# Sorted experts of a ViT tower: from six pairs of 128-token tiles to nine units of two 64-token tiles on column tiles, with eight weight places

## Chip, cores and metric

One core of one Trainium2 chip. The metric is the device time of one launch in microseconds. All data are 32-bit floats. Matrix work runs on TensorE (PE in the profile; its weight loads are PEld), the rest on VectorE (DVE), ScalarE (ACT) and GpSimd (POOL). Direct transfers are issued by SyncE, whose instruction queue the profile calls SPq; indirect ones (scatter, gather) are issued by POOL.

## What is computed

A small vision tower on 16 images of 96x96: patch embedding to 592 tokens (16 images x 37) of 192 features, then four blocks with layer norms and residuals: an attention with a mixture of experts, a two-expert feed-forward of eight experts, a second attention, and a soft mixture over 64 slots. The change is in the first mixture:

```
gates = softmax(xt @ Wg + bg);  top1 = argmax(gates)
for e in range(8):
    h = gelu(xt @ W1[e] + b1[e])      # 192 -> 768
    y = h @ W2[e] + b2[e]             # 768 -> 192
    out = where(top1 == e, y, out)
```

## The kernel before, in words

Each engine has its own program, written out by hand, and waits on semaphores; nothing reorders it. The first mixture computes each token for its own expert only. DVE counts the tokens per expert and gives each token a row (`place`) in a DRAM buffer `xsorted`, in which every expert begins at a multiple of RT = 128 rows; `tile_expert` names the expert of each of the NRT = 12 tiles of 128 rows (L1088 to L1110). POOL scatters the 592 token rows into `xsorted` with six indirect DMAs (L1534). SP then loads the tiles and the weights of their experts: W1 of one expert (96 partitions x 2 x 768, 576 KB, `w1_load`) with one row of b1 behind it, and W2 (128 partitions x 6 x 192, 576 KB, `w2_load`).

Two tiles are in flight, as a pair, with two buffers for each of W1, W2, input and result. For a pair PE runs, in this order (`tile_pair`, L702): the up matmuls of both tiles (8 of 384 columns), twelve transposes of the hidden values (L718) with the next pair's four input transposes (L699) between, and the down matmuls of both (12 of 192 columns). Each 32-bit matmul has two records in the profile. ACT applies the layer norm's scale and shift to the transposed input (L1385), the Gelu (L1393) and half of the copies out of PSUM (L1397); DVE does the other half (L1128) and copies the result (L1133). SP's loop (L430) waits for each buffer to come free and loads the next pair. After the last store of `ysorted`, POOL gathers the results with six indirect DMAs (L1540), DVE adds them (L1155), and the feed-forward block begins (L746, L763).

The last block, the soft mixture, streams the weights of 64 slots (75 MB) through two large buffers, `fc1` and `fc2`, with two places each. In the kernel before, the first group of slots (four 1,152 KB and eight 576 KB transfers, L416 to L418) is loaded into place 0 before the experts' tiles are known; the experts' buffers are cut out of place 1, which is filled only after the feed-forward block (L456). SP's queue is one: a transfer stands behind all that SP issued before.

## Time and profile before

| | us |
|---|---|
| three runs | 493.28, 496.93, 496.36 (median 496.36) |
| profiled execution | 493.54, its span 491.5 |
| scatter's first issue to its landing | 69.93 to 83.05 |
| input load of the first pair to the last result's store | 83.07 to 157.36 |
| gathers and sums, to the feed-forward's first transposes | 159.95 to 175.65 |
| soft mixture's groups, DMA busy all the time | 337 to 482 |
| DMA bytes | 104.21 MB |

A row of the chain of waits gives start, duration, engine, tile and line of a piece of the work that ended last; a piece named DMA lasts from issue to landing. A row of the timeline gives start, time in all, engine, line, operation, out<-in, shapes, count, and in brackets the idle time before and what ended it. Ends of matmuls are modelled.

### The profile page before, as it was taken

The page shows a single profiled execution, that of the slowest core. Times are in us where ns is not written, and L with a number is a line of the kernel's source. Part 1 is how long each engine was busy: PE and PEld are TensorE (multiplying, and loading weights), DVE is VectorE, ACT ScalarE, POOL GpSimd, SP SyncE. Part 2 cuts the span into 40 slices and gives each one's busy share as a digit, 9 for nine tenths or more (in the row PEclk, how much of TensorE's full clock was granted, in tenths as well). Part 3 has the DMA queues.
Part 4 walks back from the last instruction along what each step waited for, and adds up shares of the span by engine and source line. Part 5 has one row for each costly group of instructions (what it writes and reads, how often), then busy time and mean ns, then how long its engine had stood idle before and what let it go on. Part 6 is the DMA issues. An engine that isn't in the chain of part 4 may idle for free.

```text
span 491.5 us, 7810 instructions
## 1 busy us (share of the span) xinstructions
PE 363.5 (74%) x2820; PEld 260.4 (53%) x2820; DVE 153.8 (31%) x421; ACT 121.8 (25%) x268; POOL 88.3 (18%) x168
## 2 busy tenths in 40 slices
PE   3944451999997067999939988487999968585665
PEld 2733440677775046877726667354665635262433
DVE  2268641011112234433483674761011001010001
ACT  3120200644432025232201455223122202020110
POOL 2051124000000610000024650403131301030000
PEclk9977556799999558999986999857999989798979
DMA  7239984778893101133054000812999999999992
GB/s 222 43 81 272 419 325 112 206 216 235 228 240 109 37 3 33 55 89 88 25 212 174 0 2 2 339 47 65 407 411 416 411 416 413 414 416 412 418 407 63
DMA packets 45815, 104.21 MB, mean 212 GB/s; under 512 B 8486, under 2 KB 29206, under 8 KB 42210
## 3 DMA queue, kind: packets, MB, share of 16 engines
q1 hardware_dynamic: 44258, 103.00, 59.0%
q0 software_dynamic: 1536, 0.93, 0.9%
q8 instruction: 13, 0.21, 0.2%
q14 instruction: 8, 0.07, 0.0%
HBM read 100.63 MB, written 3.27 MB: 211 GB/s over the span
## 4 chain that ended last, share of the span: by engine, by line
PE 41%; SPq 26%; DMA 9%; DVE 9%; issue 5%; POOL 4%; ACT 3%; POOLq 0%; ACTq 0%; DVEq 0%
PE ps L517 36%; SPq L271 25%; DMA fc<-in_L_ffn_fc_weight 3%; DMA fc<-xsorted 3%; POOL xsorted L1534 1%; POOL t L1540 1%; PE ps L526 1%; POOL rs L1486 1%; DMA slsc<-in_L_ffn_scale 1%; PE ps L718 1%; SPq L300 1%; DMA t<-ysorted,place 1%; DMA xsorted<-t,place 1%; PE ps L699 1%; PE ps L746 1%
## 5 line engine op out<-in xcount | busy, mean ns | idle before, releaser
L517 PE MATMUL ps<-fc 128*111 128x192 f32 (+5 forms) x544 | 116.6, 381 | 4.3 <-DVE shared L1187 2.9
L517 PEld LDWEIGHTS ps<-fc 128*111 128x111 f32 (+5 forms) x544 | 85.6, 182 | 29.8 <-issue 6.5
L517 PE MATMUL ps<-fc,shared 128*32 128x192 f32 (+3 forms) x1280 | 80.2, 396 | 28.5 <-DMA fc<-in_L_ffn_fc_weight 23.1
L517 PEld LDWEIGHTS ps<-fc,shared 128*32 128x32 f32 (+2 forms) x1280 | 42.6, 117 | 62.8 <-issue 44.9
L1466 ACT ACTIVATE shared<-ps 128x384 f32<-128x384 f32 x16 | 7.0, 488 | 109.6 <-PE ps L517 109.6
L1285 DVE COPY shared<-ps 128x333 f32<-128x333 f32 x8 | 4.0, 506 | 91.2 <-PE ps L875 91.2
L526 PE MATMUL ps<-cst,t 111*96 111x111 f32 x48 | 10.3, 396 | 29.8 <-DVE t L950 25.7
L1145 DVE SCALAR_TENSOR_TENSOR a<-ps,shared,a 111x192 f32<-111x192 f32 x48 | 20.1, 418 | 33.6 <-PE ps L517 33.4
L1485 POOL TENSOR_SCALAR ve<-mv 111x3 f32<-111x3 f32 x14 | 2.8, 199 | 141.5 <-DVE mv L938 140.8
L1575 POOL TENSOR_TENSOR shared<-shared,cst 111x128 f32<-111x128 f32 x48 | 17.6, 402 | 49.3 <-PE ps L875 49.3
L517 PE MATMUL ps<-xT,fc 64*128 64x296 f32 x192 | 26.4, 422 | 0.0
L526 PEld LDWEIGHTS ps<-cst,t 111*96 111x96 f32 x48 | 7.6, 188 | 32.4 <-DVE t L950 27.4
L1432 ACT ACTIVATE fc<-ps,shared 128x296 f32<-128x296 f32 x32 | 14.4, 505 | 36.1 <-PE ps L517 36.1
L1540 POOL DMA_INDIRECT t<-ysorted,place x6 | 8.2, 1375 | 81.7 <-DMA ysorted<-fc 80.1
L1128 DVE COPY fc<-ps 128x384 f32<-128x384 f32 x12 | 6.7, 558 | 51.2 <-PE ps L718 51.1
L517 PEld LDWEIGHTS ps<-xT,fc 64*128 64x128 f32 x192 | 19.0, 197 | 5.9 <-issue 1.9
L517 PE MATMUL ps<-shared,xT 96*111 96x192 f32 (+2 forms) x96 | 20.2, 364 | 2.0 <-ACT xT L1310 1.6
L1505 POOL TENSOR_TENSOR fc<-fc,cst 96x222 f32<-96x222 f32 x32 | 19.1, 629 | 12.4 <-PE ps L517 6.4
L1568 POOL TENSOR_TENSOR shared<-shared,cst 128x128 f32<-128x128 f32 x24 | 8.9, 399 | 63.0 <-PE ps L517 44.4
L517 PEld LDWEIGHTS ps<-shared,xT 96*111 96x111 f32 x96 | 18.2, 228 | 3.7 <-issue 2.1
L1393 ACT ACTIVATE fc<-ps 128x384 f32<-128x384 f32 x24 | 11.8, 492 | 32.2 <-PE ps L517 32.2
L517 PE MATMUL ps<-fb,cst 128*128 128x384 f32 (+1 forms) x48 | 17.8, 482 | 0.0
(215 smaller groups left out, 451.0 us busy)
## 6 DMA issues: line engine op xcount, KB each, us to landing
fc<-in_L_ffn_fc_weight SPq DMA_DIRECT2D x64, 576.0 KB, 18.6
fc<-in_L_ffn_fc_weight SPq DMA_DIRECT2D x28, 1152.0 KB, 17.8
fc<-in_L_attn_W SPq DMA_DIRECT2D x24, 576.0 KB, 4.8
fc<-in_L_ffn_down_w SPq DMA_DIRECT2D x16, 192.0 KB, 3.2
fc<-in_L_ffn_fc_weight SPq DMA_DIRECT2D x2, 1536.0 KB, 8.3
fc<-in_x SPq DMA_DIRECT2D x4, 432.0 KB, 7.1
fc<-in_L_ffn_up_w SPq DMA_DIRECT2D x8, 192.0 KB, 2.4
fc<-in_L_ffn_fc_weight SPq DMA_DIRECT2D x2, 768.0 KB, 11.7
```

Of the source, the lines that this page charges most:

```text
L271: eng.dma_start(dst, src).then_inc(sem(name), 16)
L517: return pe.matmul(o, l, r, start=start, stop=stop, **k)
L526: ins = pe.transpose(ps[0:KH, j, 256 * c + TR * i:256 * c + TR * i + TR], src[:, tt, KH * c:KH * c + KH], idn[0:TR, 0:TR])
L1128: dve.tensor_copy(hk[:, u, 3:6, :].rearrange("p m n -> p (m n)"), ps[:, 5 + 2 * u, 0:384])\
L1145: dve.scalar_tensor_tensor(out=a[:, tt, :], in0=ps[0:TR, 4 + tt % 2, 0:D], scalar=gcol[:, u, tt:tt + 1], in1=a[:, tt, :], op0=ALU.mult, op ...
L1393: act.activation(hs[:, u, 384 * n:384 * n + 384], ps[:, 2 * u + n, 0:384], ACT.Gelu)\
L1432: act.activation(zT[u][:, q // 2, NH * (q % 2):NH * (q % 2) + NH], ps[:, q, 0:NH], ACT.Gelu, bias=downb[:, u, q // 2:q // 2 + 1]).then_inc ...
L1466: act.activation(hid[:, 384 * n:384 * n + 384], ps[:, n, 0:384], ACT.Gelu).then_inc(sem("hid"), 1)
L1505: ins = pool.tensor_tensor(kblk[:, j % 2, c, i, :].rearrange("p (x n) -> p x n", x=HH), bcast(kT[:, c, S * b:S * b + S], 1, HH), bcast(con ...
L1540: pool.indirect_dma_start(t[0:n, tt, :], None, ysorted, bass.IndirectOffsetOnAxis(ap=place[0:n, tt:tt + 1], axis=0))\
L1568: ins = pool.tensor_tensor(yg[:, u, c].rearrange("p q (two b) -> p q two b", two=2), bcast(ycmp[:, c, bass.ds(g * QP, QP), :], 2, 2), bcas ...
L1575: ins = pool.tensor_tensor(xe[:, tt], bcast(comb[:, tt, bass.ds(g * GS, GS)], 2, B), bcast(const("bmask", TR)[:, B * tt:B * tt + B], 1, GS ...
```

## The change

- Tiles become 64 rows (RT): 18 tiles in 9 units of two. A unit's two tiles, which can have two experts, lie side by side: 128 rows of `xs`, transposed together; the up and down matmuls of tile 0 write PSUM partitions 0 to 63, those of tile 1 partitions 64 to 127, in turns (`up`, `down`).
- Weights have RING = 8 places, three each in place 0 of `fc1` and of `fc2` and two in the old spot. W2 is read as `(p m)`, one run of 4,608 bytes per partition (before: six of 768), and the hidden values are transposed with a stride of 6.
- SP loads units 0 and 1 as soon as `tile_expert` is there, waits for the scatter, loads all nine units' inputs in two transfers, then units 2 and 3, then unit p + 4 as unit p frees its places. Loops are written out. `xsorted`'s zeros come in one transfer; `level` and `tile` tables moved to `ld_order`.
- PE interleaves units: transposes of unit p's hidden values, inputs of p + 2, up of p + 1, down of p.
- The first group of slots is loaded after all six gathers have landed.

Removed lines that the printed kernel shows are left out here.

```diff
-RT = 128
-NRT = (NTOK + NE * (RT - 1)) // RT
+RT = 64
+UNITS = ((NTOK + NE * (RT - 1)) // RT + 1) // 2
+NRT = 2 * UNITS
+UR = 2 * RT
+RING = 8
 LEVELS = -(-NTOK // RT)
...
-        w1r = carve(0, KH + 1, 2 * 2 * FF).rearrange("p (u k f) -> p u k f", u=2, k=2)
-        w2r = carve(0, 128, 2 * FT * D).rearrange("p (u m d) -> p u m d", u=2, m=FT)
+        WSET = 2 * FF + FT * D
+        spare = carve(0, 128, 2 * WSET)
+        wset = [fc1[:, 0, WSET * i:WSET * i + WSET] for i in range(3)]
+        wset += [fc2[:, 0, WSET * i:WSET * i + WSET] for i in range(3)]
+        wset += [spare[:, WSET * i:WSET * i + WSET] for i in range(RING - 6)]
+        w1r = [s[0:KH + 1, 0:2 * FF].rearrange("p (k f) -> p k f", k=2) for s in wset]
+        w2r = [s[:, 2 * FF:].rearrange("p (m d) -> p m d", m=FT) for s in wset]
...
-        xs = carve(1, RT, 2 * D).rearrange("p (u d) -> p u d", u=2)
+        xs = carve(1, UR, UNITS * D).rearrange("p (u d) -> p u d", u=UNITS)
+        hs = carve(1, UR, FF)
...
-        w2d = w["L0_attn_W2"].rearrange("e (m p) d -> e p m d", m=FT)
+        w2d = w["L0_attn_W2"].rearrange("e (p m) d -> e p m d", m=FT)
...
+        def w1_load(sp, i, e):
+            s = i % RING
+            load(sp, w1r[s][0:KH], w1d[bass.ds(e, 1)].rearrange("o p k f -> p (o k) f"), f"ld_w1_{s // 2}")
+            load(sp, w1r[s][KH:KH + 1, 0], w["L0_attn_b1"][bass.ds(e, 1)], f"ld_w1_{s // 2}")
+
+        def w2_load(sp, i, e):
+            s = i % RING
+            load(sp, w2r[s], w2d[bass.ds(e, 1)].rearrange("o p m d -> p (o m) d"), f"ld_w2_{s // 2}")
...
-            for u in range(2):
-                load(sp, xsorted[u * NRT // 2 * RT:(u + 1) * NRT // 2 * RT].rearrange("(k p) d -> p k d", p=RT),
-                     zeros.rearrange("p (k d) -> p k d", d=D), f"st_sorted_{u}")
+            load(sp, xsorted.rearrange("(k p) d -> p k d", p=UR), bcast(zeros, 1, UNITS), "xsorted_zero")
...
+            sp.wait_ge(sem("tile_expert"), 1)
+
+            def unit_load(p):
+                for i in (2 * p, 2 * p + 1):
+                    e = expert_of(sp, i)
+                    w1_load(sp, i, e)
+                    w2_load(sp, i, e)
+
+            for p in range(2):
+                unit_load(p)
+            sp.wait_ge(sem("scattered"), 16 * TT)
+            rows_of = xsorted.rearrange("(k p) d -> p k d", p=UR)
+            load(sp, xs[:, 0:2], rows_of[:, 0:2], "ld_xs_first")
+            load(sp, xs[:, 2:], rows_of[:, 2:], "ld_xs_rest")
+            for p in range(2, RING // 2):
+                unit_load(p)
+            for p in range(UNITS):
+                nxt = p + RING // 2
+                if nxt < UNITS:
+                    ex = [expert_of(sp, 2 * nxt + u) for u in range(2)]
+                    sp.wait_ge(sem("up_mm"), 2 * p + 2)
+                    for u in range(2):
+                        w1_load(sp, 2 * nxt + u, ex[u])
+                    sp.wait_ge(sem("moe_y_mm"), p + 1)
+                    for u in range(2):
+                        w2_load(sp, 2 * nxt + u, ex[u])
+                sp.wait_ge(sem("y_out"), p + 1)
+                load(sp, ysorted[p * UR:p * UR + UR], ys[:, p], "st_sorted")
+
+            for tt in range(TT):
+                sp.wait_ge(sem(f"moe_back{tt}"), 16)
             for q in range(QP):
                 fc1_load(sp, 0, q, 0)
             fc2_load(sp, 0, 0)
-
...
+            def x_transposes(p):
+                if p == 0:
+                    pe.wait_ge(sem("ld_xs_first"), 16)
+                if p == 2:
+                    pe.wait_ge(sem("ld_xs_rest"), 16)
+                if p >= 1:
+                    pe.wait_ge(sem("xk"), p)
                 for k in range(2):
-                    ins = pe.transpose(ps[0:KH, 2 * u + 1, RT * k:RT * k + RT], xs[:, u, KH * k:KH * k + KH], idn)
+                    ins = pe.transpose(ps[0:KH, 7, UR * k:UR * k + UR], xs[:, p, KH * k:KH * k + KH], idn)
                 ins.then_inc(sem("x_tp"), 1)
 
...
+            def up(p):
+
+                pe.wait_ge(sem("xk"), p + 1)
+                pe.wait_ge(sem(f"ld_w1_{p % (RING // 2)}"), 64 * (2 * p // RING) + 64)
+                for n in range(2):
+                    for k in range(2):
+                        rows = KH + 1 - k
+                        for u in range(2):
+                            ins = mm(ps[RT * u:RT * u + RT, n, 0:384], xk[0:rows, p % 2, k, RT * u:RT * u + RT],
+                                     w1r[(2 * p + u) % RING][0:rows, k, 384 * n:384 * n + 384], k == 0, k == 1)
+                    ins.then_inc(sem("up_mm"), 1)
+
+            def h_transposes(p):
+                pe.wait_ge(sem("gelu"), 2 * p + 2)
+                for n in range(2):
+                    for m in range(3):
+                        ins = pe.transpose(ps[:, 4 + n, 128 * m:128 * m + 128], hs[:, 3 * n + m:FF:FT], idn)
+                    ins.then_inc(sem("h_tp"), 1)
+
+            def down(p):
+                pe.wait_ge(sem("hk0"), p + 1)
+                pe.wait_ge(sem("hk1"), p + 1)
+                if p >= 1:
+                    pe.wait_ge(sem("y_out"), p)
+                pe.wait_ge(sem(f"ld_w2_{p % (RING // 2)}"), 32 * (2 * p // RING) + 32)
+                for m in range(FT):
+                    for u in range(2):
+                        ins = mm(ps[RT * u:RT * u + RT, 6, 0:D], hk[:, m, RT * u:RT * u + RT],
+                                 w2r[(2 * p + u) % RING][:, m, :], m == 0, m == FT - 1)
+                ins.then_inc(sem("moe_y_mm"), 1)
+
+            pe.wait_ge(sem("b2_added"), 1)
+            x_transposes(0)
+            x_transposes(1)
+            up(0)
+            for p in range(UNITS):
+                h_transposes(p)
+                if p + 2 < UNITS:
+                    x_transposes(p + 2)
+                if p + 1 < UNITS:
+                    up(p + 1)
+                down(p)
...
+            for p in range(UNITS):
+                dve.wait_ge(sem("h_tp"), 2 * p + 2)
+                dve.tensor_copy(hk[:, 3:6, :].rearrange("p m n -> p (m n)"), ps[:, 5, 0:384]).then_inc(sem("hk1"), 1)
+                dve.wait_ge(sem("moe_y_mm"), p + 1)
+                dve.tensor_copy(ys[:, p], ps[:, 6, 0:D]).then_inc(sem("y_out"), 1)
...
+            def x_features(p):
+                act.wait_ge(sem("x_tp"), p + 1)
+                if p >= 2:
+                    act.wait_ge(sem("up_mm"), 2 * p - 2)
                 for k in range(2):
...
+            x_features(0)
+            x_features(1)
+            for p in range(UNITS):
+                for n in range(2):
+                    act.wait_ge(sem("up_mm"), 2 * p + n + 1)
+                    act.activation(hs[:, 384 * n:384 * n + 384], ps[:, n, 0:384], ACT.Gelu).then_inc(sem("gelu"), 1)
+                act.wait_ge(sem("h_tp"), 2 * p + 1)
+                act.activation(hk[:, 0:3, :].rearrange("p m n -> p (m n)"), ps[:, 4, 0:384], ACT.Copy)\
+                    .then_inc(sem("hk0"), 1)
+                if p + 2 < UNITS:
+                    x_features(p + 2)
...
-            for u in range(2):
-                pool.wait_ge(sem(f"st_sorted_{u}"), 16)
+            pool.wait_ge(sem("xsorted_zero"), 16)
...
-            for u in range(2):
-                pool.wait_ge(sem(f"st_sorted_{u}"), 16 * (NRT // 2 + 1))
+            pool.wait_ge(sem("st_sorted"), 16 * UNITS)
```

SP's program between the last bias of the slots and the expert inputs, before (`in_L_ffn_fc_weight` are the slots' weights, `in_L_attn_W` W1 or W2 by its shape):

```order
L271 DMA fc<-in_L_ffn_fc_weight 128x2304 x4
L271 DMA fc<-in_L_ffn_fc_weight 128x1152 x8
L300 TENSOR_LOAD tile_expert [waits tile_expert]
L300 ISA x2
L300 TENSOR_LOAD tile_expert
L300 ISA x2
L271 ISA
L271 DMA fc<-in_L_attn_W 96x2x768
```

and now, from the fourth tile's weights on, with the inputs behind them:

```order
L280 DMA fc<-in_L_attn_W 96x2x768
L280 ISA
L280 DMA fc<-in_L_attn_b 1x768
L280 DMA fc<-in_L_attn_W 128x1152
L280 DMA fc<-xsorted 128x2x192 [waits scattered]
L280 DMA fc<-xsorted 128x7x192
```

Four tiles' weights now stand ahead of the first input in SP's queue where two W1 stood, and the slots' weights no longer stand ahead of them. The end of the stage on SP now, with the slots' weights ahead of the feed-forward's next expert (`in_L_ffn_down_w`):

```order
L280 DMA ysorted<-fc 128x192 [waits y_out] x5
L280 DMA fc<-in_L_ffn_fc_weight 128x2304 [waits moe_back3,moe_back4,moe_back2,moe_back5,moe_back1,moe_back0]
L280 DMA fc<-in_L_ffn_fc_weight 128x2304 x3
L280 DMA fc<-in_L_ffn_fc_weight 128x1152 x8
L459 UNCONDITIONAL_BRANCH
L459 ISA
L280 ISA [waits ffn_z]
L280 DMA fc<-in_L_ffn_down_w 64x3x256 x2
```

Before, the last stores stood right ahead of that load:

```order
L271 DMA ysorted<-fc 128x192 [waits y_out] x2
L447 UNCONDITIONAL_BRANCH
L447 ISA
L271 ISA [waits ffn_z]
L271 DMA fc<-in_L_ffn_down_w 64x3x256 x2
```

So twelve transfers of the slots' weights (9.4 MB) moved from ahead of the experts to ahead of the feed-forward's third expert. PE for the second half of a pair before (L718 hidden values, L699 inputs, L517 matmuls):

```order
L718 MATMUL ps<-cst,fc 128x128 [waits gelu]
L718 MATMUL ps<-cst,fc 128x128 x2
L699 MATMUL ps<-cst,fc 96x128 [waits ld_xs_1]
L699 MATMUL ps<-cst,fc 96x128
L725 REGISTER_ALU
L517 MATMUL ps<-fc 128x192 [waits hk1,hk0,ld_w2_0]
L517 MATMUL ps<-fc 128x192 x5
L517 MATMUL ps<-fc 128x192 [waits hk1,hk0,ld_w2_1]
L517 MATMUL ps<-fc 128x192 x5
```

and now for one unit in the middle (L736 hidden values, L717 inputs, L529 matmuls):

```order
L736 MATMUL ps<-cst,fc 128x128 [waits gelu]
L736 MATMUL ps<-cst,fc 128x128 x5
L717 MATMUL ps<-cst,fc 96x128 [waits xk]
L717 MATMUL ps<-cst,fc 96x128
L529 MATMUL ps<-fc 64x384 [waits ld_w1_3,xk]
L529 MATMUL ps<-fc 64x384 x7
L529 MATMUL ps<-fc 64x192 [waits y_out,ld_w2_2,hk1,hk0]
L529 MATMUL ps<-fc 64x192 x11
```

A unit has 8 up and 12 down matmuls, as many as a pair had, each now 64 wide; the next unit's up matmuls stand between the transposes and the down matmuls that need their copies.

## Rows read from the trace of the kernel before

**Rows 1.** Chain of waits, the whole span (start, us, what).
```profile
78.46 4.59 DMA xsorted<-t,place
83.07 1.93 DMA fc<-xsorted
85.13 0.65 PE ps L699 x2
...
86.72 7.80 PE ps L517 x16
...
138.24 2.73 DMA fc<-xsorted
141.44 0.66 PE ps L718 x6
142.32 9.08 PE ps L517 x40
151.39 1.31 PE ps L718 x12
152.79 4.15 PE ps L517 x24
157.36 1.63 DMA ysorted<-fc
...
168.38 4.60 DMA t<-ysorted,place
...
344.35 1.06 PE ps L882 x6
```

**Rows 2.** Stretches of the span (stretch, length, busy of five engines, clock, DMA, GB/s).
```profile
core 0: us, PE busy (x) PEld busy (x) DVE busy (x) ACT busy (x) POOL busy (x), PEclk, DMA share, GB/s
86.00:88.00 2.00, 1.72 (x4) 0.85 (x4) 0.00 (x0) 1.98 (x5) 0.00 (x0) 0.50 1.02 344
141.00:146.00 5.00, 4.98 (x34) 4.98 (x35) 1.06 (x3) 1.87 (x5) 0.00 (x0) 1.00 0.87 224
344.00:364.00 20.00, 18.32 (x266) 12.58 (x270) 2.29 (x7) 5.09 (x10) 6.39 (x18) 1.00 1.03 409
45.00:70.00 25.00, 9.21 (x47) 8.13 (x48) 17.21 (x57) 2.92 (x7) 2.19 (x5) 0.54 0.98 389
```

**Rows 3.** Timeline of SP's issues.
```profile
70.46 0.37 SPq L271 DMA_DIRECT2D fc<-in_L_attn_W  x1
139.40 0.33 SPq L271 DMA_DIRECT2D fc<-in_L_attn_W  x1
140.45 0.32 SPq L271 DMA_DIRECT2D fc<-in_L_attn_W  x1
144.79 0.40 SPq L271 DMA_DIRECT2D fc<-in_L_attn_W  x1
187.57 1.40 SPq L271 DMA_DIRECT2D fc<-in_L_ffn_down_w  x2
```

**Rows 4.** Timeline of PE and PEld.
```profile
199.66 3.27 PE L517 MATMUL ps<-xT,fc 64*128 64x296 f32 x24
288.27 0.97 PE L517 MATMUL ps<-fc 96*64 96x222 f32 x8
292.97 0.49 PEld L569 LDWEIGHTS ps<-cst,shared 128*111 128x111 f32 x4 [0.33 <-issue]
329.56 5.04 PEld L517 LDWEIGHTS ps<-shared,a 111*64 111x64 f32 x72 [0.90 <-issue]
329.59 5.12 PE L517 MATMUL ps<-shared,a 111*64 111x96 f32 x72 [0.74 <-DVE shared L1272]
353.51 4.08 PE L517 MATMUL ps<-fc,shared 128*32 128x384 f32 x48
```

**Rows 5.** The page's parts 3, 5 and 6.
```profile
q0 software_dynamic: 1536, 0.93, 0.9%
...
L1128 DVE COPY fc<-ps 128x384 f32<-128x384 f32 x12 | 6.7, 558 | 51.2 <-PE ps L718 51.1
...
L1393 ACT ACTIVATE fc<-ps 128x384 f32<-128x384 f32 x24 | 11.8, 492 | 32.2 <-PE ps L517 32.2
...
fc<-in_L_ffn_fc_weight SPq DMA_DIRECT2D x64, 576.0 KB, 18.6
```

More of the change, by code:

```diff
@@ L52 @@
 for _name, _n in (("ident", 128), ("sel", 128), ("kmask", HH), ("vmask", IPT), ("eye", S), ("cos", HD),
-                  ("sin", HD), ("bmask", TT * B), ("rev", NE), ("pmask", 2), ("mhalf", 8), ("valid", 1), ("level", LEVELS),
-                  ("lower", NE * NE), ("tile", NRT), ("before", TR), ("ones", TR)):
+                  ("sin", HD), ("bmask", TT * B), ("rev", NE), ("pmask", 2), ("mhalf", 8), ("valid", 1),
+                  ("lower", NE * NE), ("before", TR), ("ones", TR), ("level", LEVELS), ("tile", NRT)):
     CONSTS[_name] = (_at, _at + _n)
@@ L732, in _ @@
-            pe.wait_ge(sem("y_out"), 2)
-            for u in range(2):
-                pe.wait_ge(sem(f"ld_xs_{u}"), 16)
-                x_transposes(u)
-            with pe.Fori(0, NRT // 2 - 1) as p:
-                tile_pair(p, False)
-            tile_pair(NRT // 2 - 1, True)
+            def up(p):
[8 more added lines that the diff above has]
+                    ins.then_inc(sem("up_mm"), 1)
@@ L1092, in _ @@
                 step(dve.tensor_tensor(run[:, tt], run[:, tt], run[:, tt - 1], ALU.add))
-            step(dve.tensor_tensor(count, bcast(run[:, TT], 2, LEVELS), bcast(const("level", TR), 1, NE), ALU.is_gt))
+            step(dve.tensor_tensor(count, bcast(run[:, TT], 2, LEVELS), bcast(level, 1, NE), ALU.is_gt))
             step(dve.tensor_reduce(ntile[:, 0, :], count, X, ALU.add))
@@ L1103, in _ @@
                                           in1=run[:, 0:TT], op0=ALU.mult, op1=ALU.add))
-            dve.tensor_tensor(owner, bcast(const("tile", 1), 2, NE), bcast(ntile[0:1, 2, :], 1, NRT), ALU.is_ge)
+            dve.tensor_tensor(owner, bcast(tile_number, 2, NE), bcast(ntile[0:1, 2, :], 1, NRT), ALU.is_ge)
             step(dve.tensor_tensor(prow, prow, oh[:], ALU.mult))
@@ L1527, in _ @@
             root(rs, plus, "ln2")
-            for u in range(2):
-                pool.wait_ge(sem(f"st_sorted_{u}"), 16)
+            pool.wait_ge(sem("xsorted_zero"), 16)
             pool.wait_ge(sem("place"), 1)
@@ L1535, in _ @@
                                         t[0:n, tt, :], None).then_inc(sem("scattered"), 16)
-            for u in range(2):
-                pool.wait_ge(sem(f"st_sorted_{u}"), 16 * (NRT // 2 + 1))
+            pool.wait_ge(sem("st_sorted"), 16 * UNITS)
             for tt in range(TT):
```

104 lines of the change are left out of this document (10 added, 94 removed).

## Prediction

> **What bounds the kernel now.** I read the chain of waits first, then the stretches of the span, then the timeline around the experts. The chain [rows 1] runs through the experts from the first input's load at 83.07 to the last result's store at 157.36: 74.3 us, 15% of the span. In the last whole pair it waits 2.73 us for an input (138.24), which lies beside the matmuls before it but for about half a microsecond, and is PE from there to the end: 12 transposes, 40 matmul records in 9.08 us, the last 24 in 4.15. So a down record of 192 columns takes 0.17 us and an up record of 384 columns (9.08 - 4.15) / 16 = 0.31 us, and a pair, with its transposes, some 11.5 us. The DMA engines are at 0.87 in such a stretch [rows 2], but only the inputs are waited for. PE is the bound of the experts' stage. Ahead of it the scatter ends at 83.05, behind it come the store (1.63), six gathers (the last 4.60) and the feed-forward; neither changes by itself.
>
> **The change, part by part.**
>
> *PE.* Before there are 12 tiles of 20 matmuls, now 18, so 1.5 times as many; they only cost less if the two halves run side by side. Four column tiles of 32 do: 48 records of 384 columns, 14.9 us one after the other, take 4.08 [rows 4]. Two of 64 do too, less clearly: 8 records of 222 columns take 0.97 us, with their tail, where 222/192 x 0.17 x 8 = 1.6 would be serial. Against it speak 72 records of 96 columns on two column tiles in 5.12 us, no faster than serial. But there the 72 weight loads alone take 5.04, 0.07 each: columns as short as these leave the load as the bound. In a down of the new kernel 24 loads take 1.7 us, and half of 24 x 0.17 is 2.0; in an up 16 take 1.1 against 2.5. Both still fit under the matmuls. So I take up 2.6, down 2.0. Six hidden transposes with a stride cost 1.06 where the same operation is strided today (the last row of rows 1) and 0.66 without: 0.9 less the tail. Two inputs 0.2. A change between 64 and 128 columns leaves the weight load idle for 0.33 us [rows 4], half of it hidden under the last matmul's streaming: 0.15, twice a unit. Sum 5.9 to 6.0 a unit; I take 5.9. Gelu (0.49 each) has the down matmuls in front of the transposes that wait for it, the copies (0.49 and 0.56 [rows 5]) have the next up: both are covered, except in the first and the last unit.
>
> *A rule that speaks against it.* The row shows the 0.33 us at a change of width. The Trainium skill, TensorEngine Tiling (Array Packing), section Key Properties, says that changing the tiling mode, not just the tile, drains TensorE. By that rule all 18 changes would cost their 0.33 in full, 18 x 0.18 = 3 us more on PE; this falls on the end only if PE is the bound.
>
> *The weights.* They grow from 12 to 18 times 1,152 KB, from 14.2 to 21.2 million bytes. What does W1 cost? Two W1 loads issued at 139.40 and 140.45, with nothing but two b1 rows behind them until 144.79 [rows 3], move at 224 GB/s with a DMA share of 0.87 [rows 2]: 2.6 us for one by the stretch, 2.3 by its busy part. Transfers of the same 576 KB on all 128 partitions, one run of 4,608 bytes each, as the new W2, go at 409 GB/s, 1.44 us. So W1 on 96 partitions is bounded by 1.44 and 2.6; I take 2.3, the nearest row with its idle part taken off, and 3.75 us for a tile.
>
> The first issue was at 70.46, behind two reads of the table; now it is behind one, so bytes flow from about 71.5. Until the last unit's W1 has landed the queue carries 18 x 3.75 less the last two W2: 64.6 us; the scatter, half of 0.9% of the span [rows 5], 2.2; nine inputs of 96 KB, 864 KB, 2.2; four stores, 1.0. Together 70.0, and 141.5. SP's waits do not hold the queue up: place p + 4 is asked for once unit p is done, and two or more units are always waiting in line.
>
> PE alone would be ready as follows. The first four tiles, 15 us, and the scatter end at 88.7, the two inputs behind them at 89.2, against 85.0 now: the four tiles in front of the input cost 4 us there. Up of unit 0 then begins at 91.1 (1.6 as now, 0.3 for the second transpose) and takes 5.1 at a granted clock of 0.50, the lower level of 1.2 GHz, at which the first matmuls run today after PE's idle time [rows 1, 2] (the stretch from 86; 7.80 for the first 16 records); Gelu, transposes and switch 2.15; up of unit 1 at 98.35, of unit 8 seven periods later, 139.65. So PE and the queue are 2 us apart and the queue is last: up of unit 8 at 141.5. Behind it: up 2.6, down of unit 7 2.0, transposes and switch 1.05, copy and semaphores 0.75, down 2.0, result 0.6: 9.0. The last store goes out at 150.5 in place of 157.36, a gain of 6.8 us.
>
> *The slots' weights.* The twelve transfers took the stretch from 45 to 70 at 389 GB/s with all 16 engines busy and nothing waiting. Now they start when the last gather has landed (in the old time 173.0, all shifted alike): 1.6 to flow, 9.44 MB at 409 are 23.1, 197.7. The loads of the third expert, issued at 187.57, stand behind them, are 384 KB on 64 partitions, some 2 us and their receipt: about 200.3. PE needs them at 199.66 [rows 3, 4]. A loss of 0.7, between 0 and 2.5. From then on there is room.
>
> *At nothing.* The longer tables on DVE (80 and 144 elements in place of 40 and 96) are two short instructions. ACT's table reloads in the loop go, but lay under up matmuls. The early stretch loses 9.4 MB of traffic that nothing there waited for, so it gains nothing.
>
> *Sum.* 6.8 - 0.7 = 6.1. The profiled execution's own 493.54 becomes 487.4. It is 2.8 below the median of the three runs, 496.36; the four times together average 495.0, and from there I forecast 488.9, rounded to 489.0.
>
> **The rivals.**
>
> *PE bounds the stage.* If W1 loads faster in a long queue than in pairs, PE's 139.65 decides and starts at most 2 us sooner: the gain is 8.0 to 10, time 485 to 487. For it: engines that finish a W1 early can go on with the next W2; against: the W1 pairs had no pause between them and still went at 224. Here a rule bears: the Trainium skill, Advanced Engine Details and Errata, section DMA Bandwidth Details, gives 16 ports into SBUF of 27.2 GB/s, each tied to 8 partitions. An estimate by that page: eight partitions of 6,144 bytes through one port are 1.8 us for a W1, a tile 3.25, and PE decides. The trace agrees that 96 partitions are no faster than 128, but shows 2.3.
>
> *The weights are slower than counted.* Place: W1, mixed with stores and W2 in one queue. At 4.09 us a tile (3.75 + 6.1/18) nothing is gained; from there it is a loss of 18 us for each us. At 4.5, W1 at 3.1, below any rate in these rows, the time is 495.0 + 7.4 = 502. For it: W1 is half again as slow as its bytes, for no reason that a row shows; against: the stretch's whole rate, idle parts included, gives 2.6 and a tile of 4.04, still a gain of 1.
>
> *The halves do not run side by side.* Then a unit is 5.9 + 2.6 + 2.0 = 10.5, up of unit 8 lies at 177, its tail is 15, the end 192: 35 us slower, 530. The 72 records are its case, the 48 and the 8 stand against it.
>
> *The change does not do what it says.* The results' gathers ahead of the slots' weights gain nothing by themselves, since those weights lay before the experts until now; only the 0.7 is in it.
>
> **How the numbers follow.** My forecast, weights last, has 54%: a gain between 1 and 8.5. PE last 23%, slower weights 16%, no overlap 7%. A measurement of this kernel tells about 1% from no change, 5 us. The forecast's case gains over 5 in two thirds (0.36), else is within; PE last is all faster (0.23); slower weights stay within 1% in over half (0.09) and lose in the rest (0.07); no overlap loses (0.07). Faster 0.59, same 0.27, slower 0.14. The range goes from the second case's best, 495 - 10 and 4 for the spread of the runs, 481, to tiles of 4.2 us, 499.
>
> **What would show it.** Right: up records of 64 columns come in pairs that overlap, a unit's up in 2.5 to 2.7 us; the first input transpose near 89; DMA share near 1 from 72 to 145, with up of units 6 to 8 waiting for W1; the last store near 150; the slots' weights between the gathers and the third expert's load, PE waiting there under 2.5 us; the rest as before, shifted. Wrong: a store of the last result after 157 or before 146, a unit's up over 4 us, PE at the half clock in the units, or a wait for slots' weights in the soft mixture.

## The result, and the profile after

The changed kernel takes 510.1 us (median of four runs, 506.8 to 513.8) where the kernel before took 495.0 beside it: a ratio of 1.030, with an interval of 1.026 to 1.035. It is slower; forecast were 489.0 and a range of 481 to 499. The profiled execution took 511.14 us, its span 509.3, 17.8 longer than that of before.

| us | before | forecast | after |
|---|---|---|---|
| scatter's first issue | 69.93 | 69.9 | 71.99 |
| first input's transposes | 85.13 | near 89 | 94.49 |
| up of the last unit | - | 141.5 | 162.67 |
| last result's store goes out | 157.36 | 150.5 | 171.72 |
| first gather | 159.95 | 153 | 173.63 |
| third expert of the feed-forward | 199.66 | 193.6 | 216.20 |

The timeline of PE after (a row: start, time in all, engine, line, operation, out<-in, shapes, count, and in brackets the idle time before and what ended it), which answers to [rows 1, 4]:

```profile
94.49 0.63 PE L717 MATMUL ps<-cst,fc 128*96 128x128 f32 x2 [18.06 <-DMA fc<-xsorted]
...
103.36 4.76 PE L529 MATMUL ps<-fc 97*64 97x384 f32 x40
108.05 1.07 PE L736 MATMUL ps<-cst,fc 128*128 128x128 f32 x6
108.96 0.38 PE L717 MATMUL ps<-cst,fc 128*96 128x128 f32 x2
109.27 4.76 PE L529 MATMUL ps<-fc 97*64 97x384 f32 x40
...
115.93 4.76 PE L529 MATMUL ps<-fc 97*64 97x384 f32 x40 [0.68 <-DMA fc<-in_L_attn_b]
...
123.07 4.76 PE L529 MATMUL ps<-fc 97*64 97x384 f32 x40 [1.16 <-DMA fc<-in_L_attn_b]
...
133.54 7.16 PE L529 MATMUL ps<-fc 97*64 97x384 f32 x40 [4.49 <-DMA fc<-in_L_attn_b]
...
143.92 6.44 PE L529 MATMUL ps<-fc 97*64 97x384 f32 x40 [2.00 <-DMA fc<-in_L_attn_b]
...
153.81 6.44 PE L529 MATMUL ps<-fc 97*64 97x384 f32 x40 [2.23 <-DMA fc<-in_L_attn_b]
...
162.67 4.76 PE L529 MATMUL ps<-fc 97*64 97x384 f32 x40 [1.41 <-DMA fc<-in_L_attn_b]
...
189.45 3.54 PE L769 MATMUL ps<-cst,a 111*64 111x111 f32 x18 [18.15 <-DVE a L973]
193.66 1.74 PE L529 MATMUL ps<-xT,shared 64*96 64x296 f32 x12 [0.68 <-ACT xT L1433]
...
199.59 3.27 PE L529 MATMUL ps<-xT,fc 64*128 64x296 f32 x24
...
216.20 5.30 PE L529 MATMUL ps<-xT,fc 64*128 64x296 f32 x24 [4.56 <-DMA shared<-in_L_ffn_down_b]
```

Where a unit does not wait, its period is 109.27 - 103.36 = 5.91 us, and 16 up and 24 down records take 4.76 in it, where 0.31 and 0.17 us a record, one after the other, would make 9.0: the two halves run side by side. But six units wait for W1 and its b1 row (the semaphore counts both), 12.0 us together, and after the three longest waits the same 40 records take 7.16, 6.44 and 6.44 in place of 4.76, 5.8 us more. The granted clock shows why, in the stretch from 130 of the next view (columns as in [rows 2]):

```profile
76.00:92.00 16.00, 0.43 (x3) 0.22 (x2) 1.88 (x5) 0.00 (x0) 4.98 (x4) 0.50 1.02 278
92.00:100.00 8.00, 4.56 (x16) 1.79 (x18) 0.00 (x0) 3.34 (x6) 0.00 (x0) 0.50 0.91 253
100.00:110.00 10.00, 9.41 (x70) 5.62 (x68) 1.47 (x3) 3.91 (x10) 0.00 (x0) 0.96 1.03 276
...
130.00:140.00 10.00, 6.46 (x34) 3.53 (x36) 0.00 (x0) 0.98 (x2) 0.00 (x0) 0.66 1.03 260
140.00:150.00 10.00, 8.01 (x56) 5.46 (x54) 0.91 (x2) 2.27 (x5) 0.00 (x0) 0.83 1.03 252
...
100.00:140.00 40.00, 33.08 (x242) 21.13 (x240) 4.22 (x9) 11.90 (x27) 0.00 (x0) 0.90 1.03 267
```

The DMA engines are busy without a break from 100 to 160 (share 1.02 to 1.03) and yet move only 250 to 280 GB/s, where the slots' weights went at 409 with the same share [rows 2]. That is the main reading: the queue of weights became the bound, at a tile's 1.18 MB in some 4.4 us (at 267 GB/s, the last line). The timeline of SP shows the queue's two ends:

```profile
72.02 0.35 SPq L280 DMA_DIRECT2D fc<-in_L_attn_W  x1
...
80.20 0.36 SPq L280 DMA_DIRECT2D fc<-in_L_attn_W  x1
91.55 0.92 SPq L280 DMA_DIRECT2D fc<-xsorted  x2
...
143.90 2.59 SPq L280 DMA_DIRECT2D fc<-in_L_attn_W  x2
...
171.72 0.32 SPq L280 DMA_DIRECT2D ysorted<-fc  x1
186.85 9.52 SPq L280 DMA_DIRECT2D fc<-in_L_ffn_fc_weight  x12
199.52 1.40 SPq L280 DMA_DIRECT2D fc<-in_L_ffn_down_w  x2
```

The last scatter, issued at 80.53, has landed at 91.55, when SP may issue the first input: 11.0 us, where it took 4.59 before [rows 1]. It lands among the last of the four tiles queued around it: the fourth tile's W2, issued at 80.20, lands at 93.8.

### The profile page after: what moved, and what is told of

Read it like the earlier page. It is cut to its first block, busy times and chain, and to the rows that moved or that the text cites. A ratio compares the mean times of both kernels' runs of the same rounds, so it can differ in the third digit from the quotient of the medians.

```text
span 509.3 us, 7811 instructions
## 1 busy us (share of the span) xinstructions
PE 359.0 (70%) x2916; PEld 247.6 (49%) x2916; DVE 150.2 (29%) x415; ACT 111.8 (22%) x249; POOL 87.6 (17%) x168
## 4 chain that ended last, share of the span: by engine, by line
PE 32%; issue 22%; SPq 21%; DMA 9%; DVE 8%; POOL 5%; ACT 3%; ACTq 0%; POOLq 0%; DVEq 0%
PE ps L529 28%; SPq L280 21%; DMA fc<-in_L_ffn_fc_weight 4%; DMA shared<-in_L_ffn_down_b 3%; POOL xsorted L1547 2%; POOL t L1552 1%; PE ps L538 1%; DMA slsc<-in_L_ffn_scale 1%; POOL rs L1500 1%; DMA t<-ysorted,place 1%; PE ps L769 1%; ACT fc L1347 1%; PE ps L905 1%; DVE t L1257 1%; DVE shared L988 0%
## 5 line engine op out<-in xcount | busy, mean ns | idle before, releaser
L529 PE MATMUL ps<-fc 128*64 128x192 f32 (+5 forms) x664 | 109.1, 406 | 16.6 <-DMA fc<-in_L_attn_b 12.0
L529 PE MATMUL ps<-fc,shared 128*32 128x192 f32 (+3 forms) x1280 | 81.6, 401 | 28.0 <-DMA fc<-in_L_ffn_fc_weight 22.6
L529 PEld LDWEIGHTS ps<-fc 128*64 128x64 f32 (+4 forms) x664 | 74.2, 161 | 47.3 <-issue 30.9
L529 PEld LDWEIGHTS ps<-fc,shared 128*32 128x32 f32 (+2 forms) x1280 | 42.7, 118 | 63.7 <-issue 46.6
L529 PE MATMUL ps<-xT,fc 64*128 64x296 f32 x192 | 28.1, 442 | 4.6 <-DMA shared<-in_L_ffn_down_b 4.6
L529 PEld LDWEIGHTS ps<-xT,fc 64*128 64x128 f32 x192 | 19.8, 205 | 11.0 <-issue 6.1
L529 PE MATMUL ps<-shared,xT 96*111 96x192 f32 (+2 forms) x96 | 21.1, 376 | 0.6 <-ACT xT L1356 0.4
L529 PEld LDWEIGHTS ps<-shared,xT 96*111 96x111 f32 x96 | 19.0, 236 | 2.7 <-issue 1.0
L1152 DVE COPY fc<-ps 128x192 f32<-128x192 f32 x9 | 3.2, 357 | 55.1 <-PE ps L529 55.1
L529 PE MATMUL ps<-fb,cst 128*128 128x384 f32 (+1 forms) x48 | 17.8, 482 | 0.0
L717 PE MATMUL ps<-cst,fc 128*96 128x128 f32 x18 | 4.0, 307 | 19.0 <-DMA fc<-xsorted 18.1
## 6 DMA issues: line engine op xcount, KB each, us to landing
fc<-in_L_ffn_fc_weight SPq DMA_DIRECT2D x64, 576.0 KB, 18.4
```

Source lines behind the costliest of these rows:

```text
L529: return pe.matmul(o, l, r, start=start, stop=stop, **k)
```

## The experiments

All times are medians of runs beside runs of the kernel before, whose own median lay between 492.8 and 494.9; ratios are against it.

### What the weights cost, and why

**No reload** (e3_no_reload). Only the first eight tiles' weights are loaded, and the waits count only these:

```diff
-                if nxt < UNITS:
+                if False:
...
-                pe.wait_ge(sem(f"ld_w1_{p % (RING // 2)}"), 64 * (2 * p // RING) + 64)
+                pe.wait_ge(sem(f"ld_w1_{p % (RING // 2)}"), 64)
```

> The changed kernel with the weights of the first eight tiles alone: the units 4 to 8 compute with the weights already in their places, so the output is not the reference's, and ten of eighteen weight loads are left out. Theory B: no unit waits for weights, the period is 5.9 throughout, the granted clock stays at 1.0 (from the second unit on), the last result's store goes out near 154 in place of 171.5, time 510 - 17 = 493 (490 to 496). Rival (PE, ACT and the late first input alone set the length, the waits for weights lie beside other waits): over 503.

Measured: 492.2 (ten runs, 489.7 to 496.3), ratio 0.999 (0.995 to 1.002). Its PE timeline has no wait in the units:

```profile
94.38 0.63 PE L717 MATMUL ps<-cst,fc 128*96 128x128 f32 x2 [18.37 <-DMA fc<-xsorted]
...
144.23 4.76 PE L529 MATMUL ps<-fc 97*64 97x384 f32 x40
```

The input comes as late as in the changed kernel, up of the last unit 18.4 us sooner. The 17.9 us that the time falls are the 12.0 of waits and the 5.8 of slower records together. The two are not separate prices: each wait ends when a load lands, so faster records would most likely have met longer waits (not run). What is left, 492 where 489.0 were forecast, is mostly the late input (94.4 against some 89).

**W1 as 128 partitions** (e4_w1_full).

```diff
-            load(sp, w1r[s][0:KH], w1d[bass.ds(e, 1)].rearrange("o p k f -> p (o k) f"), f"ld_w1_{s // 2}")
+            load(sp, wset[s][:, 0:1152], w1d[bass.ds(e, 1)].rearrange("o p c -> p (o c)"), f"ld_w1_{s // 2}")
```

> The changed kernel with W1's 576 KB read and written as 128 partitions of one run of 4,608 bytes, as W2 is, in place of 96 partitions of two runs of 3,072; the b1 row is cut to half its columns, and the up matmuls read other columns, so the output is not the reference's; number and size of all else stay. Theory B1 (W1's form, 96 partitions, is what makes a tile cost 4.45 us in place of 3.75): the tile falls to 3 to 3.3 us, the stretch from 100 on moves over 340 GB/s, the units wait 2 us or less in all, time 510 - 14 = 496 (493 to 500). Rival B2 (the rate falls for any mix of weights, b1 rows, stores and scatter in this queue, not for W1's form): 260 to 280 GB/s as before, time 508 to 512.

Measured: 487.0 (485.9 to 488.3), ratio 0.985 (0.981 to 0.988), 23 us below the changed kernel with the same number of bytes, less half of each b1 row. Stretches of this kernel:

```profile
94.00:100.00 6.00, 5.41 (x26) 2.44 (x24) 0.27 (x1) 2.83 (x6) 0.00 (x0) 0.72 1.03 415
100.00:140.00 40.00, 40.00 (x329) 25.47 (x327) 5.78 (x13) 15.38 (x34) 0.00 (x0) 1.00 0.89 354
```

With a share of 1.03 the queue now moves 415 GB/s, 2.84 us a tile; later it has pauses, since PE is the bound, busy without a gap and at the full clock. Up of unit 8 stands at 140.99. It went further than expected: 493 to 500 was the forecast of the theory that it bears out. This is the proof that W1's form on 96 partitions, not the bytes, set the time.

**What about 96 is slow?** Three variants keep W1's 576 KB. In e5_w1_one_run each partition holds two neighbouring rows, one run of 6,144 bytes; in e6_w1_split W1 is cut into 128 and 64 partitions; in e13_other_half every second tile lies on partitions 32 to 127.

```diff
-        w1d = w["L0_attn_W1"].rearrange("e (k p) f -> e p k f", k=2)
+        w1d = w["L0_attn_W1"].rearrange("e (p k) f -> e p k f", k=2)
```

> The changed kernel with W1 still on 96 partitions, but each partition holding two neighbouring rows, so one run of 6,144 bytes in place of two of 3,072; the inputs are transposed with a stride of 2 and the layer norm's scale and shift are loaded once more in that order. Theory R (the runs of 3,072 bytes make W1 slow): the stretch of the units moves over 340 GB/s, no unit waits 2 us, time 487 to 493. Theory P (96 of 128 partitions make it slow, whatever the run): 250 to 285 GB/s as before, time 505 to 513.

```diff
+            load(sp, w1r[s][:, 0], w["L0_attn_W1"][bass.ds(e, 1), 0:128].rearrange("o p f -> p (o f)"), f"ld_w1_{s // 2}")
+            load(sp, w1r[s][0:64, 1], w["L0_attn_W1"][bass.ds(e, 1), 128:D].rearrange("o p f -> p (o f)"), f"ld_w1_{s // 2}")
```

> The changed kernel with W1 in two transfers, rows 0 to 127 on all 128 partitions (384 KB) and rows 128 to 191 on 64 partitions (192 KB), runs of 3,072 bytes as before, b1 behind row 191; the matmuls contract over 128 and 65 rows in place of 96 and 97. Theory R (runs of 3,072 bytes): nothing gained, 505 to 513. Theory P (fewer than 128 partitions): two thirds of W1 go at 400 GB/s, the last third at half that or less, a tile costs 3.4 to 3.9 us in place of 4.45, the units wait little, time 489 to 500. If it comes to 487, neither the run nor the count of partitions is it, but that 96 partitions do not share out evenly.

```diff
+            lo, row = (32, 0) if s % 2 else (0, KH)
+            load(sp, w1r[s][lo:lo + KH], w1d[bass.ds(e, 1)].rearrange("o p k f -> p (o k) f"), f"ld_w1_{s // 2}")
```

> The changed kernel with the W1 of every second tile on partitions 32 to 127 in place of 0 to 95, same bytes, same runs, same number of partitions; PE reads the old rows, so the output is not the reference's. Theory H (the halves: of a W1's bytes two thirds go to partitions 0 to 63): now each unit's two W1 load both halves alike, the stretch of the units moves over 350 GB/s, the units hardly wait, time 487 to 492. Theory N (the number: 96 do not share out over 16 engines as 128 do): 260 to 290 GB/s, time 503 to 512, as the changed kernel.

Measured: 509.3 (503.9 to 513.0), 499.7 (497.1 to 502.8) and 512.2 us (511.2 to 514.4); ratios 1.034 (1.027 to 1.041), 1.012 (1.008 to 1.017), 1.038 (1.031 to 1.044). The same stretch of each, in this order:

```profile
100.00:140.00 40.00, 39.24 (x272) 23.45 (x270) 5.13 (x11) 14.48 (x32) 0.00 (x0) 0.86 1.02 291
```

```profile
100.00:140.00 40.00, 35.69 (x272) 22.48 (x270) 5.13 (x11) 14.11 (x31) 0.00 (x0) 0.97 1.03 287
```

```profile
100.00:140.00 40.00, 33.98 (x260) 21.78 (x256) 5.14 (x11) 13.86 (x31) 0.00 (x0) 0.97 1.03 274
```

Longer runs help a little (291 GB/s, 4.05 us a tile), 128 and 64 partitions about as much (4.1 us a tile, where 3.4 to 3.9 was expected), the other half of the partitions hardly. In time only the split gains clearly; e5_w1_one_run spreads from 503.9 to 513.0, and its profile is that of the fastest run. Together with the later e8_w1_full_right, which moves 402 GB/s with the changed kernel's runs of 3,072 bytes on 128 partitions, this says that it is the number of partitions below 128, not the run and not which half they lie in. Why fewer partitions are slower no run shows; how their packets divide over the DMA engines is one candidate that was not tried. The Trainium skill, SBUF — State Buffer, section Door 1: The DMA port swizzle, gives partitions 0 to 63 one half of the ports and 64 to 127 the other. By that map 96 partitions from 0 put two thirds of W1 on one half, and the third variant evens that out from tile to tile; the trace shows hardly a gain from it, 274 against 267 GB/s.

**Which transfer is slowed?** The page adds all transfers up; the records of the DMA packets in the traces keep them apart by their bytes. Mean time of one packet in ns, from 100 to 140 (e4_w1_full: to 120):

| | W1's packets | W2's, 4,608 bytes | GB/s |
|---|---|---|---|
| the kernel before, a pair of W1 (139 to 147) | 197 (3,072 bytes) | - | 219 |
| the kernel before, slots' weights (344 to 364) | 124 (the slots', 3,072 bytes) | 182 (the slots') | 409 |
| the changed kernel | 200 (3,072 bytes) | 266 | 267 |
| e6_w1_split | 182 (3,072 bytes) | 252 | 287 |
| e5_w1_one_run | 379 (6,144 bytes) | 231 | 291 |
| e13_other_half | 204 (3,072 bytes) | 244 | 274 |
| e8_w1_full_right | 124 (3,072 bytes) | 186 | 402 |
| e4_w1_full | 183 (4,608 bytes, W1 and W2 alike) | 183 | 407 |

So W1 on 96 partitions is as slow in the long queue as it was in the pairs before, and it slows the W2 beside it, which lies on all 128: 266 ns a packet in place of 182. Over 16 engines, 192 packets of a W1 are 2.4 us and 128 of a W2 are 2.1; at the share of 1.03 the two make the 4.4.

### The scatter and the early stretch

> The changed kernel with the weights of only one unit (two tiles) in front of SP's wait for the scatter, those of the second unit behind the inputs. Theory A (the weights in the same DMA engines hold the scatter up): the last scatter lands some 6 us after its issue in place of 10.9, the first input transpose stands near 89 in place of 94.5. If the late first input set the end of the experts, the last store moves by as much, time 510 - 5 = 505. Theory B (the weights' transfers, 4.45 us a tile, set the end, and the late input is hidden behind them): the queue stands empty for some 5 us while the scatter ends, the last store is 2 to 6 us later or equal, time 510 to 515.

The edit of e2_one_unit_ahead: ahead of SP's wait `for p in range(2): unit_load(p)` becomes `unit_load(0)`, and the loop behind the inputs begins at unit 1. Measured: 505.3 (502.4 to 507.7), ratio 1.022 (1.016 to 1.028). The last scatter, issued at 80.31, had landed when SP issued the input at 84.68, 4.4 us later. The first input came 7.1 us sooner, the last unit 4.5, with 10.8 us of waits for weights still in the way. The time is that of theory A, but it doesn't separate the two. On e4_w1_full, whose units wait for nothing, the same edit does (e15_full_one_ahead):

> e4_w1_full with one unit's weights in place of two ahead of the wait for the scatter (the output is not the reference's, as there). The first input comes 4 us earlier (87 in place of 91), PE sets the units' length, so 483 (481.5 to 484.5). Rival (the second unit's weights, now behind the inputs, come too late and give it back): 486 to 489, with a wait of several us before the second unit's up matmuls.

Measured: 483.0 (482.4 to 484.1), ratio 0.978 (0.972 to 0.983), as expected, 4 us under the kernel with two units ahead. Its PE timeline:

```profile
87.88 0.63 PE L717 MATMUL ps<-cst,fc 128*96 128x128 f32 x2 [11.04 <-DMA fc<-xsorted]
...
96.52 4.76 PE L529 MATMUL ps<-fc 97*64 97x384 f32 x40
```

The second unit's up does not wait. The first input comes 3.1 us sooner than in e4_w1_full (90.95 there), up of the last unit 3.3 (137.67 against 140.99). So two tiles more in front of the scatter cost 3 to 4 us in this kernel, where PE bounds the units.

> The kernel before once more, for its early stretch alone. Its first profile has the scatter's first issue at 69.93; the changed kernel's five profiles have it at 70.42 to 71.99. If the change costs something early, it stands at 69.9 within 0.3 again; if that stretch varies by itself, it falls between 70.3 and 72.

The kernel before once more (e7_before_look, one run): the scatter's first issue stands at 70.98 (495.0 us in all), a microsecond after the first profile's, and e1_slots_late, a variant of the changed kernel, has it at 70.42. That stretch varies by itself; two profiles do not tell whether any of the 2.1 us is the change's.

### The slots' weights

> The changed kernel with one thing moved: the first group of slots' weights is loaded behind the feed-forward's last expert, next to the second group, and no longer behind the results' gathers. Theory 1 (the slots' weights stand ahead of the third expert's down load and cost the feed-forward its waits): the wait of 4.6 us before the third expert and the 2 us near it go, the first third-expert matmul moves from 216.2 to about 210, time 510.1 - 5 = 505 (503 to 507). Rival (those waits are the load's own latency, or they are given back in the attention that follows): 510, within 2. Rival (the slots' weights are too late for the soft mixture): over 512, with PE waiting for fc_weight at its start.

The edit of e1_slots_late moves `fc1_load(sp, 0, q, 0)` and `fc2_load(sp, 0, 0)` behind SP's wait for the feed-forward's last matmuls. Measured: 507.8, but ten runs lie between 495.5 and 512.1 (the four below 503 at a ratio of 1.009), so the time tells nothing here. The same edit on e4_w1_full (e14_full_slots_late):

> e4_w1_full with the slots' first group behind the feed-forward (the output is not the reference's, as there). The third expert's first matmuls came 25.7 to 26.8 after the feed-forward's first transposes with the slots' weights ahead, 24.2 to 24.7 without: 1.6 us less, 485.4 (484.5 to 486.3). Rival (the attention or the soft mixture takes it back): 487.

Measured: 485.6 (482.8 to 488.9), ratio 0.983 (0.978 to 0.989), 1.3 us less than without the edit; the intervals overlap, so the trace must decide. Its feed-forward, first transposes and third expert, ahead of the same rows of e4_w1_full, which has the weights in front:

```profile
167.26 3.54 PE L766 MATMUL ps<-cst,a 111*64 111x111 f32 x18 [18.10 <-DVE a L970]
...
191.22 3.27 PE L526 MATMUL ps<-xT,fc 64*128 64x296 f32 x24
```

```profile
167.81 3.54 PE L769 MATMUL ps<-cst,a 111*64 111x111 f32 x18 [18.18 <-DVE a L973]
...
193.58 3.27 PE L529 MATMUL ps<-xT,fc 64*128 64x296 f32 x24 [1.65 <-DMA shared<-in_L_ffn_down_b]
```

From start to start 23.96 and 25.77 us, the kernel before has 24.01: the slots' weights ahead of the third expert cost 1.8. The changed kernel's wait of 4.56 says more than it costs. There the twelve matmuls at 193.66 took 1.74 us, where the kernel before takes 3.27 for them, so PE came earlier to the same late load; from start to start it needed 26.75 (216.20 - 189.45), 2.7 more than before.

### A version of the reference's values

W1 with its bias has 193 rows, more than 128 + 64, so the fast form needs surplus rows. In e8_w1_full_right rows 0 to 127 and 64 to 191 are loaded, 768 KB, and b1 replaces a surplus row:

```diff
+            for k in range(2):
+                load(sp, w1r[s][:, k], w["L0_attn_W1"][bass.ds(e, 1), 64 * k:64 * k + 128].rearrange("o p f -> p (o f)"),
+                     f"ld_w1_{s // 2}")
...
+                sp.wait_ge(sem(f"ld_w1_{p % (RING // 2)}"), 64 * (2 * p // RING) + 64)
+                for i in (2 * p, 2 * p + 1):
+                    b1_load(sp, i, ex[i])
```

> The changed kernel with W1 on all 128 partitions and the reference's values: two transfers of 384 KB, rows 0 to 127 and rows 64 to 191, so 64 rows come twice and a W1 is 768 KB in place of 576; b1's row is written over one of the surplus rows, behind a wait of SP for W1. The up matmuls contract over 65 and 128 rows. Theory P (the count of partitions is the price, not the bytes): W1 at some 400 GB/s takes 2.0 us, a tile 3.4 in place of 4.45, though it has a sixth more bytes; the stretch of the units moves over 350 GB/s, the units hardly wait, time 488 (485 to 492). Rival (runs of 3,072 bytes, or SP's new waits for W1, hold it): over 496, with PE waiting for in_L_attn_b in several units.

Three more have the same form. e9_full_one_late puts one unit ahead of the scatter and the slots' weights behind the feed-forward; e10_order_one and e11_order_two also issue b1 elsewhere in SP's order, with one and two units ahead.

> The kernel of e8_w1_full_right, with the weights of one unit in place of two ahead of the wait for the scatter, and the first group of slots' weights behind the feed-forward. With PE as the bound of the units, an input that lands earlier counts in full: the last scatter lands about 6 in place of 9 us after its issue, the first input transpose stands near 88, 4 us less, and the feed-forward's third expert no longer waits for its load, 1 to 2 us less: time 482 (479 to 486). Rival (the second unit's weights come too late, or the attention takes the feed-forward's gain back): no better than e8_w1_full_right within 1.5.

> The kernel of e9_full_one_late with SP's order mended: each of the first units' b1 rows are issued right behind that unit's own weights, no longer behind the next unit's, and the four loads of scale and shift have a semaphore of their own and stand behind the slots' biases. In e9_full_one_late unit 1 waited 6.96 us for its b1 row and ran at the half clock behind it. Expected: that wait under 1 us, the first input near 87.5, the last store near 146 to 148, time 485 (482 to 488), 2% under the kernel before. Rival (weights with 64 rows twice, 3.4 us a tile and 61 us in all, set the end from 88 on): up of unit 8 not before 150, time 490 to 493.

> The same, but two units' weights ahead of the wait for the scatter. The scatter lands some 3 us later than in e10_order_one, but the weights' queue has no pause. If PE sets the units' length, 3 us above e10_order_one, 488; if the weights do, 2 to 4 us below it.

Measured, in this order: 494.5 (ratio 1.002, 0.999 to 1.004), 494.8 (1.001, 0.998 to 1.004), 501.9 (1.016, 1.012 to 1.019), 494.8 (1.003, 1.000 to 1.006). The rate came out as the count of partitions has it; the stretch of e8_w1_full_right:

```profile
100.00:140.00 40.00, 37.79 (x276) 24.49 (x278) 5.14 (x11) 13.92 (x31) 0.00 (x0) 0.91 1.03 402
```

A tile with a sixth more bytes takes 3.42 us in place of 4.4. The times did not follow. The up matmuls that waited longest, in the PE timelines of the four in the same order:

```profile
109.41 8.13 PE L561 MATMUL ps<-fc 65*64 65x384 f32 x40 [1.90 <-DMA fc<-in_L_attn_b]
```

```profile
106.20 7.78 PE L558 MATMUL ps<-fc 65*64 65x384 f32 x40 [6.96 <-DMA fc<-in_L_attn_b]
```

```profile
131.21 7.59 PE L558 MATMUL ps<-fc 65*64 65x384 f32 x40 [8.21 <-DMA fc<-in_L_attn_b]
```

```profile
125.42 7.95 PE L558 MATMUL ps<-fc 65*64 65x384 f32 x40 [7.45 <-DMA fc<-in_L_attn_b]
```

In each it is the b1 row that comes last. SP issues it when its W1 has landed, and it then lands behind what stands in the queue: e8_w1_full_right has unit 2's W1 at 99.6, issues the b1 rows from 100.17 on, and their landing lets PE go at 109.41; that wait and the slower records behind it are 5.3 of the 7.1 us by which its last unit lies behind e4_w1_full's (148.05, 140.99). In e9_full_one_late unit 1's rows, issued from 96.41 on, land at 106.1. In e10_order_one and e11_order_two SP's waits, which hold up all behind them, also leave the queue short: from 100 to 120 the DMA share is 0.77 in both.

So b1 went to POOL, which has nothing else to do there (e12_pool_bias):

```diff
+            for p in range(UNITS):
+                ex = [expert_of(pool, 2 * p + u) for u in range(2)]
+                pool.wait_ge(sem(f"ld_w1_{p % (RING // 2)}"), 64 * (2 * p // RING) + 64)
+                for u in range(2):
+                    b1_load(pool, 2 * p + u, ex[u])
             pool.wait_ge(sem("st_sorted"), 16 * UNITS)
```

> The form of W1 of e8_w1_full_right without SP's waits: POOL, which does nothing during the units, waits for each unit's W1 and issues its two b1 rows; SP's queue runs through. Ahead of the scatter stand unit 0's weights and unit 1's W1, the slots' weights stand behind the feed-forward, scale and shift have their own semaphore. In e10_order_one and e11_order_two single waits of 7.4 to 8.2 us for b1 rows followed from SP's waits. Expected: no unit waits over 1.5 us, first input near 88.5, up of unit 8 near 139, last store near 148, time 485 (482 to 489), under the kernel before by 1.5 to 2%. Rival (weights with 64 rows twice, 6.8 us a unit, set the end): units of 6.8 us in place of 5.9, waits of 0.9 in each, time 490 to 494. Rival (a b1 row by POOL's queue lands late behind the weights, as the scatter does): waits for in_L_attn_b of several us in the units, 495 or more.

Measured: 492.1 (twelve runs, 490.3 to 493.8), ratio 0.997 (0.994 to 1.001): 18 us under the changed kernel, level with the kernel before. POOL's issues of b1 rows for units 5 to 7, and the up matmuls that wait for them:

```profile
122.44 1.07 POOL L281 DMA_DIRECT2D fc<-in_L_attn_b  x2 [5.89 <-DMA fc<-in_L_attn_W]
129.44 1.06 POOL L281 DMA_DIRECT2D fc<-in_L_attn_b  x2 [5.92 <-DMA fc<-in_L_attn_W]
136.44 1.07 POOL L281 DMA_DIRECT2D fc<-in_L_attn_b  x2 [5.94 <-DMA fc<-in_L_attn_W]
```

```profile
127.92 4.76 PE L548 MATMUL ps<-fc 65*64 65x384 f32 x40 [0.15 <-DMA fc<-in_L_attn_b]
...
134.95 4.76 PE L548 MATMUL ps<-fc 65*64 65x384 f32 x40 [1.05 <-DMA fc<-in_L_attn_b]
...
142.70 6.45 PE L548 MATMUL ps<-fc 65*64 65x384 f32 x40 [1.76 <-DMA fc<-in_L_attn_b]
```

Both rivals are at work. A unit's W1 lands every 7.0 us, where PE would need 5.9; and its b1 rows land 5.4 to 6.2 us after the first of them is issued (units 2 to 7). The second matters more: unit 2's W1 has landed at 101.9, and PE is ready for it only at 107.4. By an estimate from these rows, with b1 there as soon as W1, PE at 5.9 a unit would reach unit 8 at 142.8 and its W1 would be there at 143.4, where up of unit 8 starts at 150.08. Of the 12.4 us by which that lies behind e15_full_one_ahead's 137.67, 2.2 are the later input, 3.1 the slower first two units, and 7.1 the waits and slower records from unit 2 on. A right form of W1 on 128 partitions without surplus rows, or with b1 that does not wait for W1, was not tried.

## Why the prediction was wrong

**The step that failed** is the 3.75 us for a tile, and in it the 1.44 for a W2. That price came from a stretch in which every transfer lay on all 128 partitions; in the experts' queue each W2 runs beside W1 on 96 partitions, and there a W2 took 2.1 us of the DMA engines' time (266 ns a packet in place of 182). The other term, "I take 2.3" for a W1, held: 2.4 at 200 ns a packet, or 2.3 at the share of 1.03, as in the pairs it was read from. So a tile took 4.4, beyond the rival's breakeven of 4.09. The error of method was to price each transfer in a stretch of its own and to add: no bound of the prediction let a W2 become slower, and its upper bound of 2.6 was put on W1, where the slowness did not come in.

**The sum with what was measured.** The first weights' packets move at 73.0, where bytes were to flow from 71.5: 1.5 more. Eighteen tiles at 4.4 are 79.6 where 67.5 were put, 12.1 more, nearly all of it W2's (18 times 0.63, from 1.44 to 2.07, is 11.3). All other bytes, 2.1 MB (23.3 MB in all from 71.5 to 163), cost 7.9 at 267 GB/s in place of the 5.4 put for scatter, inputs and stores, 2.5 more. That moves 141.5 to 157.6, and by 158.2 nearly all of unit 8's W1 has landed: a load reports its landing in parts, each a step of its semaphore, and 32 of the 36 steps for the two W1 and their b1 rows are in. The other four come from 159.9 to 162.53, when the DMA share has already fallen (0.37 from 160 to 163), and up starts at 162.67. The prediction had no term for these last parts, 4.3 us; what holds them up no run shows. "Less the last two W2" was right in its order: the last W2 lands at 165.4.

**PE's terms held.** The unit of 5.9 measured 5.91. PE alone, from the first input to up of unit 8, was put at 50.45 (139.65 - 89.2) and took 49.85 in e3_no_reload (144.23 - 94.38). The tail of 9.0 took 9.05 (171.72 - 162.67). A change of column width was put at 0.15, half of the idle weight load, and the unit's 5.91 fits that; a single change was not measured by itself. The rule weighed there, that changing the tiling mode drains TensorE (the Trainium skill, TensorEngine Tiling (Array Packing), section Key Properties), would by the prediction's pricing make a unit 6.3, an estimate; the trace's 5.91 does not bear that price out.

**The scatter.** That it lands when the four tiles ahead have landed was in the sum (88.7); the tiles' price was too low, 91.55 in place of 88.7. The input was put 0.5 behind that and took 2.9, from 91.55 to 94.49; before it took 1.93 [rows 1]. So half of the 5.3 us by which it came late was its own load, a term put too low.

**The slots' weights** were put at 0.7, between 0 and 2.5, and cost 1.8 on e4_w1_full; in the changed kernel the stretch is 2.7 longer than before.

**The rivals.** Weights slower than counted, at 16%, is what happened, though for another reason than it gave: it put the 4.5 of a tile down to W1 (3.1), and it was W2 that grew. Its 502 lacked the later start, the side traffic at the lower rate and the late last parts. PE as the bound is what the kernel becomes with 128 partitions: 485 to 487 were given for it, 487.0 measured, in a kernel whose first input comes later than that rival had it (90.95, not 89.2) and whose W1 is not the one it thought of, so the agreement is in part luck. The rule named there (the Trainium skill, Advanced Engine Details and Errata, section DMA Bandwidth Details: 16 ports of 27.2 GB/s, each for 8 partitions) gave 1.8 for a W1, an estimate; the trace's 2.4 is above it, and 128 partitions at 415 GB/s are near the 435 of all 16. The halves do run side by side.

## What to carry to other kernels

Count a queue of transfers at the rate at which a mix of the same forms ran busy without a break; where the trace shows each form only by itself, let the upper bound allow that one slows the other. A load on fewer than 128 partitions can cost more than its bytes, itself and in the loads beside it: here a tile with 768 KB of W1 on 128 partitions took 3.42 us, one with 576 KB on 96 took 4.4. When a bound moves from an engine to its queue, everything put ahead in that queue (four tiles before a scatter, 9.4 MB before a small load, a W1 before a 3 KB bias that may be issued only then) and every wait of its issuing engine has a price that it did not have before.
